# Turning the gated product by a DMA transpose of two 16-bit halves in place of TensorE transposes

## The diff under test

Up to the tail, VectorE writes the gated product to the PSUM tile that held the turned product before, untransposed. ScalarE copies it to a 16-bit high half, in the same odd stage, behind the next tanh, its scaled copy and its square; VectorE subtracts that from the product for a low half behind the low half of tanh. The two halves lie in one of two on-chip buffers, and one DMA transpose (128 x 768, 16-bit) turns both into the tile that the down product reads. The down product waits on that transfer, and an up product now waits on the job before's gated product. The tail's own jobs keep the turn on TensorE.

```diff
 JOB_OF += [JOBS0[TILES + 1] + x for x in range(SLOTS - XFIRST)]
+TURNED = JOBS0[TILES + 1]
+assert TURNED % 2 == 0
 
...
         qp = sb("qp", [P, 2, NC, P], F16)
-        hid = sb("hid", [P, H])
+        halves = [sb(f"halves{i}", [P, 2, len(HK) * P], F16) for i in range(2)]
+        gate_out = [half[:].rearrange("p a h -> p (a h)")[:, 0:2 * H].bitcast(F32) for half in halves]
+        hid = gate_out[0]
         ht = sb("ht", [P, 2, len(HK), P], F16)
...
         ps_n = pb("ps_n", [P, 512])
+        padded = ps_t[:].rearrange("p k t -> p (k t)")
+        prod = padded[:, 0:H]
         tanh_bank = pb("tanh", [P, 2, NC, B])
...
 
+            def halves_turned(pos, j):
+
+                n = pos.jobs(j)
+                sp.wait_ge(s["hts_rdy"], n + 1)
+                if n:
+                    sp.wait_ge(s["y_mm"], n)
+                sp.dma_start_transpose(ht[:].rearrange("p a k t -> p (a k) t"),
+                                       halves[n % 2][:].rearrange("p a h -> p (a h)")).then_inc(s["ht_in"], 16)
+
             def residual_in(pos):
...
             def tile_part(pos, chain, ffn, experts, last=False):
+                if pos.tile > XTILE:
+                    halves_turned(pos, -1)
                 if ffn:
...
                         residual_in(pos)
+                    if ffn and i in (2, 4):
+                        halves_turned(pos, i // 2 - 1)
+                    if experts and i == 6:
+                        halves_turned(pos, 2)
                     if chain and i == 3:
...
 
+            halves_turned(tail_pos(0), -1)
             sp.wait_ge(s["todo_rdy"], len(GROUPS))
...
 
-                act.wait_ge(s["up_mm"], pos.jobs(j) + 1)
-                act.activation(hid[:], ps_g[:, 0:H], ACT.Silu, scale=1.0 / (SW * SX)).then_inc(s["sg_rdy"], 1)
+                n = pos.jobs(j)
+                act.wait_ge(s["up_mm"], n + 1)
+                if pos.tile > TILES:
+                    act.wait_ge(s["ht_in"], 16 * (TURNED - 1))
+                elif n >= 2:
+                    act.wait_ge(s["ht_in"], 16 * (n - 1))
+                act.activation(hid if pos.tile > TILES else gate_out[n % 2], ps_g[:, 0:H], ACT.Silu, scale=1.0 / (SW * SX)).then_inc(s["sg_rdy"], 1)
 
             def hidden_lead(pos, j):
-                act.wait_ge(s["ht_mm"], pos.jobs(j) + 1)
+                n = pos.jobs(j)
+                act.wait_ge(s["h_rdy"], n + 1)
+                act.activation(halves[n % 2][:, 0], padded, ACT.Copy).then_inc(s["hth_rdy"], 1)
+
+            def turned_lead(pos, j):
+                act.wait_ge(s["ht_mm"], pos.jobs(j) - TURNED + 1)
                 act.activation(ht[:, 0], ps_t[:], ACT.Copy).then_inc(s["hth_rdy"], 1)
...
                         velocity(pos, i)
-
-                    if before and i == 0:
-                        hidden_lead(pos, -1)
                     if ffn and not experts and i in (1, 3):
                         gate_of(pos, i // 2)
-                    if ffn and i in (2, 4):
-                        hidden_lead(pos, i // 2 - 1)
-                    if experts and i == 6:
-                        hidden_lead(pos, 2)
                     if chain and i % STAGES == 0:
...
                                            scale=SX).then_inc(s["qh_rdy"], 1)
+                    if ffn and i in (1, 3) or experts and i in (5, 7):
+                        hidden_lead(pos, i // 2)
                     if pos.tile in FIRST_OF[1:] and i == 0:
...
                     weighted(pos, x - 1, x - 1)
-                    hidden_lead(pos, x)
+                    turned_lead(pos, x)
 
...
                 tile_part(Pos(n), n < TILES, n > 0, X_AT[n] > 0, n > 0 and X_AT[n - 1] > 0)
-            pos = tail_pos(0)
-            hidden_lead(pos, -1)
             for it in range(NTAIL):
...
                 dve.wait_ge(s["sg_rdy"], pos.jobs(j) + 1)
-                stt(hid[:], ps_u[:, 0:H], SH / (SW * SX), hid[:], ALU.mult, ALU.mult).then_inc(s["h_rdy"], 1)
+                last = pos.tile > TILES
+                stt(hid if last else prod, ps_u[:, 0:H], SH / (SW * SX), hid if last else gate_out[pos.jobs(j) % 2],
+                    ALU.mult, ALU.mult).then_inc(s["h_rdy"], 1)
 
             def hidden_rest(pos, j):
+                n = pos.jobs(j)
+                dve.wait_ge(s["hth_rdy"], n + 1)
+                tt(halves[n % 2][:, 1], padded, halves[n % 2][:, 0], ALU.subtract).then_inc(s["hts_rdy"], 1)
+
+            def turned_rest(pos, j):
                 dve.wait_ge(s["hth_rdy"], pos.jobs(j) + 1)
...
                             piece_lo(dve, n)
-                    if before and i == 0:
-                        hidden_rest(pos, -1)
-                    if ffn and i in (2, 4):
-                        hidden_rest(pos, i // 2 - 1)
-                    if experts and i == 6:
-                        hidden_rest(pos, 2)
                     if chain:
                         tanh_rest(pos, i)
+                    if ffn and i in (1, 3) or experts and i in (5, 7):
+                        hidden_rest(pos, i // 2)
                     if routed:
...
             pos = tail_pos(0)
-            hidden_rest(pos, -1)
             dve.wait_ge(s["todo_rdy"], len(GROUPS))
...
             def up_of(pos, j, x, weights):
+                if pos.jobs(j):
+                    pe.wait_ge(s["h_rdy"], pos.jobs(j))
                 for k in range(NC):
...
             def down_of(pos, j, weights, first=True, final=True):
-                pe.wait_ge(s["hts_rdy"], pos.jobs(j) + 1)
+                n = pos.jobs(j)
+                if n < TURNED:
+                    pe.wait_ge(s["ht_in"], 16 * (n + 1))
+                else:
+                    pe.wait_ge(s["hts_rdy"], n + 1)
                 for k, (_, hn) in enumerate(HK):
...
                         down_of(pos, 1, shared(1), first=False)
-                    if experts and i == 5:
-                        turn_of(pos, 2)
                     if experts and i == 6:
...
                         down_of(pos, 2, expert(e[0]))
-                        turn_of(pos, 3)
                     if chain and i == 6 and pos.tile - 1 in FIRST_OF[1:]:
```

More of the change, by code:

```diff
@@ L225, in build @@
         todo = sb("todo", [1, 2 * SLOTS], I32)
-        tok = [sb(f"tok{i}", [P, 1], I32) for i in range(TAGS)]
+        toks = sb("toks", [P, TAGS], I32)
+        tok = [toks[:, i:i + 1] for i in range(TAGS)]
         ws = [cols[:, 6 + i:7 + i] for i in range(TAGS)]
@@ L246, in build @@
                  "qsum psum1 psum3 psum3a psum4 qh_rdy qp_rdy "
-                 "up_mm sg_rdy h_rdy ht_mm hth_rdy hts_rdy y_mm lg_mm sc_rdy route "
+                 "up_mm sg_rdy h_rdy ht_in ht_mm hth_rdy hts_rdy y_mm lg_mm sc_rdy route "
                  "chosen_rdy rank_mm idx_rdy list_rdy list_mm todo_rdy "
@@ L319, in piece_lo @@
             eng.scalar_tensor_tensor(lo, raw, SW, hi, ALU.mult, ALU.subtract).then_inc(s["w_lo"], 1)
-        first_buf = first_buf + [qp[:].rearrange("p a b c -> p (a b c)").bitcast(F32), hid[:]]
+        first_buf = first_buf + [qp[:].rearrange("p a b c -> p (a b c)").bitcast(F32), hid]
         first_pieces = [(coupling[:, k, :], N, cw[:, 0, k, :], cw[:, 1, k, :]) for k in range(NC)]
@@ L367, in expert_tags_in @@
                 tag_in = s[f"tag_in{slot % TAGS}"]
-                sp.dma_start(tok[slot % TAGS][:].bitcast(F32), xs[bass.ds(row, P), N:N + 1],
+                sp.dma_start(tok[slot % TAGS].bitcast(F32), xs[bass.ds(row, P), N:N + 1],
                              allow_slow_non_contiguous=True).then_inc(tag_in, 16)
@@ L561, in add_result @@
                 pool.indirect_dma_start(
-                    out=out[:, :], out_offset=bass.IndirectOffsetOnAxis(ap=tok[pos.xjobs(x) % TAGS][:, 0:1], axis=0),
+                    out=out[:, :], out_offset=bass.IndirectOffsetOnAxis(ap=tok[pos.xjobs(x) % TAGS], axis=0),
                     in_=y[pos.xjobs(x) % 2][:], in_offset=None, compute_op=ALU.add).then_inc(s["y_free"], 16)
@@ L1020, in tail_part @@
                     hidden(pos, x)
-                    hidden_rest(pos, x)
+                    turned_rest(pos, x)
             dve.wait_ge(s["set_up"], 1)
@@ L1156, in tile_part @@
                             down_of(pos, -1, expert(e[-1]))
-                        turn_of(pos, 0)
                     if ffn and i == 2:
@@ L1167, in tile_part @@
                         down_of(pos, 0, shared(0), final=False)
-                        turn_of(pos, 1)
                     if last and i == 3:
```

## What the kernel has to compute

```python
def _derivative(q, p, drive, coupling, bias):
    i_couple = jnp.tanh(q) @ coupling.T
    dq = q - q ** 3 / 3.0 - p + drive + i_couple + bias
    dp = EPSILON * (q + ALPHA - BETA * p)
    return (dq, dp)
# 64 steps of fourth-order Runge-Kutta, q clipped; xf = all states as 4096 x 512
y, g = jnp.split(xf @ shared_gw.T, 2, axis=-1)
shared = silu(g) * y @ shared_dw.T
scores = sigmoid(xf @ gate_w.T)
# the top 2 of (scores + gate_bias) for each token, weights scores / their sum
for e in range(8):
    g_e, u_e = jnp.split(xf @ up_w[e].T, 2, axis=-1)
    out = out + (silu(g_e) * u_e) @ down_w[e].T * we[:, None]
return x + shared + out
```

## Baseline

| | |
|---|---|
| time, median of three | 1366.2 us |
| the profiled execution's own time, and its span | 1363.36 us, 1361.6 us |
| busy in the whole span: TensorE, VectorE, ScalarE, GpSimd | 1218.5, 1062.1, 696.4, 835.5 us |
| busy from 230 to 1160 us (930.0 us): TensorE, VectorE, ScalarE, GpSimd | 882.8, 801.6, 496.3, 602.5 us |
| granted TensorE clock there, and mean busy share of the DMA engines | 0.98, 0.36 |
| busy from 1160 to 1362 us (the tail): TensorE, VectorE | 186.2, 68.1 us |
| turns from 230 to 1160 us, and from 1160 us on | 96, 29 |
| one up product, first matmul's start to last one's end (805.28 to 809.02 us) | 3.7 us |
| gated product on VectorE, high half on ScalarE, low half on VectorE | 0.52, 0.48, 0.55 us |

### Its profile

How to read it: one execution, slowest core, us unless ns; L and a number is a source line. 1 busy time by engine, 2 the same in 40 slices (tenths; PEclk the granted TensorE clock), 3 DMA queues, 4 the chain that set the end, 5 groups by cost and what they waited for, 6 DMA issues and landing times.

```text
span 1361.6 us, 46031 instructions
## 1 busy us (share of the span) xinstructions
PE 1218.5 (89%) x17664; PEld 881.6 (65%) x17664; DVE 1062.1 (78%) x2952; ACT 696.4 (51%) x1915; POOL 835.5 (61%) x1003
## 2 busy tenths in 40 slices
PE   3767667777999999999999999999999999999996
PEld 3555545555777677767777777777777777765664
DVE  6888898888888888888888888888888888851111
ACT  5666656565555555545555545555555554522222
POOL 5777767576665757566766666665666665742222
PEclk9898889898999999999999999999999999999999
DMA  7323324122333424343434344333433333466664
GB/s 254 130 76 114 107 101 125 46 48 64 57 84 65 90 49 91 59 95 63 85 64 95 64 80 80 72 74 59 95 57 84 58 89 64 88 147 107 92 94 62
DMA packets 170870, 116.67 MB, mean 86 GB/s; under 512 B 134752, under 2 KB 143072, under 8 KB 169376
## 3 DMA queue, kind: packets, MB, share of 16 engines
q1 hardware_dynamic: 154672, 75.90, 24.9%
q0 software_dynamic: 15984, 37.83, 14.4%
HBM read 39.95 MB, written 46.74 MB: 64 GB/s over the span
## 4 chain that ended last, share of the span: by engine, by line
PE 54%; DVE 25%; POOL 8%; ACT 6%; issue 6%; DMA 1%; SPq 0%; POOLq 0%; DVEq 0%; ACTq 0%
PE ps_g L1077 13%; PE ps_u L1077 13%; PE ps_y L1091 10%; PE ps_rk L1058 5%; PE ps_rk L1053 5%; PE ps_rk L1054 5%; DVE th L820 3%; DVE tanh L770 2%; POOL expert_rows L543 2%; DVE q L795 2%; DVE tanh L757 2%; ACT th L615 2%; DVE arena L319 2%; DVE base L776 2%; PE ps_t L1084 2%
## 5 line engine op out<-in xcount | busy, mean ns | idle before, releaser
L1053 PE MATMUL ps_rk<-th,cw 128*128 128x64 f16 x4096 | 286.6, 196 | 93.2 <-ACT th L615 81.2
L1053 PEld LDWEIGHTS ps_rk<-th,cw 128*128 128x128 f16 x4096 | 266.5, 100 | 113.3 <-ACT th L615 91.8
L1091 PE MATMUL ps_y<-arena,ht 128*128 (+3 forms) x1215 | 289.8, 384 | 1.7 <-DVE ht L963 1.6
L1054 PE MATMUL ps_rk<-th,cw 128*128 128x64 f16 x4096 | 286.3, 196 | 0.0
L527 POOL TENSOR_TENSOR p<-p,vel 128x256 f32<-128x256 f32 x192 | 143.3, 746 | 216.7 <-ACT vel L623 131.6
L1054 PEld LDWEIGHTS ps_rk<-th,cw 128*128 128x128 f16 x4096 | 261.3, 100 | 6.4
L1077 PE MATMUL ps_g<-arena 128*128 x852 | 256.4, 314 | 3.3 <-DMA arena<-expert_rows 3.3
L516 POOL TENSOR_TENSOR vel<-q,p 128x256 f32<-128x256 f32 x256 | 221.7, 866 | 59.8 <-DVE q L795 39.0
L1077 PE MATMUL ps_u<-arena 128*128 x852 | 256.4, 314 | 0.0
L1077 PE MATMUL ps_g<-arena,qp 128*128 128x352 f16 x768 | 231.5, 314 | 0.0
L1077 PE MATMUL ps_u<-arena,qp 128*128 128x352 f16 x768 | 231.3, 314 | 0.0
(11 more groups left out here) (138 smaller groups left out, 2338.7 us busy)
## 6 DMA issues: line engine op xcount, KB each, us to landing
arena<-in_up SPq DMA_DIRECT2D x10, 1408.0 KB, 7.6
result<-res SPq DMA_DIRECT2D x33, 256.0 KB, 2.0
drv<-in_drive SPq DMA_DIRECT2D x64, 128.0 KB, 2.3
res<-in_rows SPq DMA_DIRECT2D x32, 256.0 KB, 3.7
arena<-in_down SPq DMA_DIRECT2D x20, 256.0 KB, 5.3
arena<-in_down SPq DMA_DIRECT2D x10, 192.0 KB, 6.4
arena<-expert_rows SPq DMA_TRANSPOSE x71, 4.7
tok<-expert_rows SPq DMA_DIRECT2D x71, 0.5 KB, 2.3
```

Source lines behind the costliest of these rows:

```text
L1053: mm(ps_rk[:, o], lo, th[:, 0, k], start=o == k == 0, stop=False)
L1054: mm(ps_rk[:, o], hi, th[:, 0, k], start=False, stop=False)
L1091: last = mm(ps_y[:], ht[0:hn, a, k], weights(hn, b, UP + k * N, N), start=first and k == 0 and a == b, stop=final and k == len(HK) - 1 and ...
```

## Expected

The prediction took TensorE, busy 882.8 of 930.0 us where recurrence and expert work interleave, as the bound. 1366.2 us less 17 for turns plus 2 for the last tile's exposed transfer gave 1351 us, range 1332 to 1378.

## Measured

The kernel now needs 6.3% more time.

The changed kernel takes 1453.07 us (median, 1447.5 to 1458.31) against 1365.76 us before in the same comparison: ratio 1.0634, 95% interval 1.0591 to 1.0677. It is 87 us slower where I had forecast 15 us less. The profiled execution took 1456.9 us, its span is 1455.1 us.

The account below looks back on a forecast made before the run.

Parts of the forecast that it names:

- only move: VectorE and ScalarE passes over the product: same number, moved behind the next tanh, taking about half a microsecond from even stages.
- 17 us from the turns that leave TensorE: Recurrence stretch: 96 turns removed, TensorE sheds 32 to 40 us, of which some 17 us are on the path.
- hidden except in the last tile: New DMA transposes: landing 3.2 us after issue, typically hidden behind about 4.9 us of TensorE work before the down product.
- the strongest way to a slower kernel: Transfers queue, land 6 us after issue; 1.1 us wait replaces 0.4 us turn in 96 jobs; about 1400 us; slower overall 0.21.
- the term for the last tile: Last tile, without recurrence: the transfer is exposed, taking 2 to 3 us off the gain.

## Looking back

### Why the prediction was wrong

A tile is two time steps of the recurrence, in eight stages (0 to 7). In each of them TensorE's coupling product, VectorE, ScalarE and GpSimd form the next state and its tanh in turn: this is the loop, and TensorE fills the rest with feed-forward products.

**The main cause is the place of VectorE's low-half pass in its own order.** The gated product is split into a 16-bit high half (ScalarE) and the rest, a low half (VectorE); so is tanh. The change put VectorE's pass over the product behind tanh's low half and ahead of the next derivative, on the recurrence's path. With the transfers left out, and only this pass put back to where VectorE waits for tanh anyway, the kernel went from 1443.0 to 1360.3 us; the place of the high half on ScalarE made no difference after that (1358.5 us with both put back). That is 83 us. The transfers added some 10 us, and the turns that left TensorE gave back 6 us; together this is 86 of the 87 us that were measured.

**The step that failed** is the sentence that the two passes "only move", out of even stages where TensorE has 3.6 us of filler and doesn't need the time. It put the price of the new place at nothing; it was 83 us. I counted passes and looked at TensorE's slack, and didn't ask what VectorE had been doing in the old place. It had been idle there: between the new state and tanh's low half it waits for ScalarE's tanh, and the 0.54 us pass fitted into the gap. In the new place it adds its 0.56 us to the loop, and ahead of it VectorE waits, 0.56 us at one place, for ScalarE's high half, which the change put behind the scaling of the drive (the recurrence's input), itself waiting for GpSimd. (The description of the change names only tanh, its copy and its square ahead of the high half. In two of a tile's four such places the scaling stands there too, and in the other two a copy of the state.) From tanh's low half to the next state VectorE needs 3.90 us at one such place where it needed 3.11 us. With the high half moved ahead of that scaling and that copy, and nothing else, the kernel took 1408.7 us instead of 1453.1 us: 44 us are the wait and what hangs on it, and the rest of the 83, by difference 38 us, goes with the pass itself. Over 21 tiles the loss shows mainly in three stages: stage 3 is 1.15 us longer on average (5.90 against 4.75 us), stage 0 0.95 us (6.27 against 5.32) and stage 4 0.85 us (5.84 against 4.99).

The Trainium skill, "PSUM — Partial Sum Buffer", section "Engine vs sequencer instructions", says that the queues of ScalarE, VectorE and GpSimd are strictly first in, first out. The trace agrees: VectorE stands still for 0.56 us before the low half at 896.61 us although the next derivative behind it needs nothing of it.

**A part of this loss that I had not counted is TensorE's clock.** In stage 3 of one tile TensorE was busy for 3.68 of 6.28 us, and over the next stage its granted clock is 0.76, a mean of its two levels of 2.4 and 1.2 GHz; that stage took 6.45 us against 4.99 us at 1.00. In 12 of 21 tiles stage 4 was slowed in this way, which makes 17.9 of the 66.1 us that these tiles lost (stage 4 took 122.70 us in all instead of 104.79). With the high half moved up it was 4 of 21 tiles (110.86 us), and with the low half alone put back, and no transfers, none (104.78 us).

**The gain was mis-sized too.** I expected 17 us from the turns that leave TensorE, by their 2% share of the chain of waits. The turns did leave, and the odd stages fell from 3.67 to 3.35 us. But with both passes in their old places and no transfers at all, the kernel gained 6.4 us: in two tiles TensorE had 2.2 us less to do and the tiles were 0.5 us shorter. In one tile, stage 1 was 0.34 us shorter, and stages 3 and 0 were 0.33 and 0.32 us longer (5.30 and 5.62 us instead of 4.97 and 5.30): the time came back as waits for the loop, TensorE's waits for the next tanh over 21 tiles rising from 7.2 to 23.7 us. Busy 883 of 930 us, TensorE looked like the bound. But in stage 3 of that tile it had been busy only 4.02 of 4.97 us before the change, so there the recurrence through the other three engines set the time already.

**The transfers were judged nearly right.** I took them as hidden except in the last tile, for 2 to 3 us, and named late landing as the strongest way to a slower kernel. Without them the changed kernel took 1443.0 us instead of 1453.1 us. In the two profiled executions, whose spans differ by 12.8 us, 7.6 us lie behind the last state, where TensorE waits on the transfers (5.1 us in two waits) with no recurrence to fill in. Beside the recurrence, over 21 tiles, the profile lists no wait of TensorE on them. So that way to slower was not the one that happened, and the term for the last tile was 2 to 3 us where 7.6 us were measured.

### What to carry to other kernels

In a kernel with a serial loop through several engines, a pass has a price by its place: find for each engine the gap in which it waits for the loop, and move nothing out of that gap without asking what the loop pays at the new place. Before moving work between engines or stages, list what stands ahead of each consumer in its own in-order queue, and what that in turn waits for. An engine that is 95% busy may still free almost nothing when relieved: compare its stage lengths with the loop's own latency, stage by stage.

### What the runs showed of the hardware

- The new DMA transposes (128 x 768, 16-bit, on-chip to on-chip) left the tiles with recurrence nearly untouched: with all of them left out, 21 such tiles took 824.1 us instead of 828.8 us and the whole kernel 10.1 us less, although the hardware queue's share of the DMA engines was 32.5% with them and 24.0% without.
- Short idle times went ahead of TensorE's lower clock, but their length alone doesn't tell whether it falls. In every second tile stage 3 has the longer idle time. In the changed kernel this is 2.6 us (two gaps, 1.68 and 0.92 us in one tile), and all 10 such stages among the 21 tiles were followed by a slowed stage 4. With the high half moved up it is 2.15 us, followed by a slowed stage 4 in 4 of 10. With both passes ahead of tanh in the same odd stage it is 2.07 us, and 8 of 10. With the low half in its old place and no transfers it is 1.6 us, and none of 10.
